# Sums compacted by DMA before their reciprocals, seven halved steps per half, the first context load on GpSimd's queue, and weight items inside the layer norms

## The chip, the cores and the metric

The kernel runs on one Trainium2 chip, the same program on all 8 cores, each core with one of the 8 sequences of the batch. Nothing is exchanged between cores. The metric is the device time in microseconds of the slowest core. Each core has TensorE (PE), VectorE (DVE), ScalarE (ACT) and GpSimd (POOL), and SyncE (SP), which here only issues DMAs.

## What is computed

A pre-norm block: attention with a squared-ReLU weighting in place of a softmax and a clipped relative position term, then a linear layer with ternary weights.

```python
def _layernorm(x, axis=-1, eps=1e-5):
    m = jnp.mean(x, axis=axis, keepdims=True)
    v = jnp.var(x, axis=axis, keepdims=True)
    return (x - m) / jnp.sqrt(v + eps)
...
        qkv = (iQ @ Wa.T + ba).reshape(b, s, 3, H, AD)
        scores = jnp.einsum('bhqd,bhkd->bhqk', q, k)
        rp = jnp.clip(pos[None, :] - pos[:, None], -K_REL, K_REL) + K_REL
        scores = scores + jnp.einsum('bhqd,qkd->bhqk', q, rel_emb[rp])
        t = jax.nn.relu(scores / 8 + sn_bias)
        t = t * t
        attn = t / (t.sum(-1, keepdims=True) + EPS)
        ctx = jnp.einsum('bhqk,bhkd->bhqd', attn, v)
        return ctx.transpose(0, 2, 1, 3).reshape(b, s, H * AD) @ Wo.T + bo
...
        w_ternary = ste_quantize(weight)      # clip(round(w / scale), -1, 1)
        scale = jnp.maximum(jnp.mean(jnp.abs(weight)), EPS)
        return jnp.einsum('bsi,oi->bso', x, w_ternary * scale)
...
    x = x + _L0_attn_ref(_layernorm(x, axis=-1), ...)
    x = x + _L0_ffn_ref(_layernorm(x, axis=-1), L0_ffn_weight)
```

(The two long lines of the reference are shortened here; S is 2048, D is 1024, 16 heads of 64.)

## The kernel before

Most products are done in bf16 with each operand split into a high and a low part, in two or three products per sum. The work has four stages.

**First stage.** `x` is worked off in 16 tiles of 128 rows. For tile t, DVE takes the statistics and normalizes (`first_norm`: `statistics`, `normalize`, `low_tile`), ACT makes the square root and the high part (`deviation`, `high_tile`), PE transposes the tile (`transposes`), ACT and DVE copy it out (`copy_high`, `copy_low`, L943), PE forms V (`v_tile`, `v_part`, L558), DVE adds the bias (`evac_v`), and GpSimd stores V to DRAM. In the loop over t, DVE does copy_low(t+1), first_norm(t+2), evac_v(t), in that order; PE needs the copies of tile t+1 when V of tile t is done. Every fourth tile PE also forms a quarter of Q and K of the first pair of heads (`proj`, L581). V of chunk t can be stored in two forms: as f32, or, where `halved_chunk(t)` says so, as two bf16 halves, which costs DVE three more instructions (L959 to L965).

In the same loop the 24 blocks (items) of the two other weights are prepared: items 0 to 7 take absolute sums of the feed-forward weight, 8 to 15 split the output weight in two (`high_wo` on ACT, then `prepare` on DVE, L1064), 16 to 23 make the ternary weight (L1073, L1075). `FIRST` says which items belong to which tile; where a tile has three, one stands ahead of copy_low (`early`), the others behind evac_v (`late`). An item is loaded by SP into one of two slots of `ws`, and its result goes from `ch` or `bl` to DRAM (`wprep`) on GpSimd's queue. The item two later uses the same slot and has to wait until that store has landed (semaphores `g_w`).

**Attention.** 8 pairs of heads, each with two halves of 1024 queries (hf = 0 to 15), each with 16 chunks of 128 keys: 256 steps s, c = s % 16. One step has two groups, b = 0 and 1, of 512 queries of both heads. For each group:

- PE: `scores(s, b)`, 6 matmuls (L630) into the bank sc[b]; near the diagonal also `differences` (L656, L663).
- ACT: `clip` (Relu, L1347) from sc[b] to a slot of `tb`, then `square` (L1356). A clip for which `by_vector(s, b)` holds is done on DVE (L1142) instead: five steps (c = 7, 9, 11, 13, 15) of each half of the last pair, b = 1.
- DVE: `add` (L1134; a copy, L1131, at c = 0) sums the squares over the chunks in `ac`.
- PE: `context(g)`. In full form 2 matmuls in f32 (L695). In a halved step (c = 6, 8, 10, 12, not in the last pair) 6 in bf16 (L684): high part of the square by both halves of V, and low part by the high half. The low part is made by DVE (`low_half`, L1122).

`tb` has 6 slots, three steps' worth: a clip waits for the contexts and the add of the step three before (`p_av`, `v_add`). PE works in pairs of steps: scores of an odd s, half of a projection of the next pair of heads (`between`, 12 matmuls, L581), scores of s+1, and then the four contexts of s-1 and s. In the last pair there is nothing to project.

At the end of a half, PE sums `ac` over the partitions (`row_sum`, L603) with a matrix of ones, so that each sum stands in 64 partitions; it waits for all adds of the half. DVE copies the sums to `rs` (`sum_out`, L1110), takes the reciprocals of the two halves of `rs` (L1148, c = 1 and 2), multiplies the context by them at c = 4 (L1153), and splits it into `ch` at c = 5 (L1158, L1161). GpSimd stores both parts to DRAM (`store_context`, L1423). Beside that, DVE has `split_q` and `split_k` after every fourth step (at ls % 4 == 3, where ls = s % 32), which wait for PE's projection, and `low_band`, `split_wk`, `split_wq` at other steps. GpSimd's queue holds, in the order of the code, for each pair p: the context of half 2p-1, then four band stores of pair p+1 (L1409 copies within `pt`, L1413 stores; they wait for steps 5, 9, 13 and 17 of pair p), then the context of half 2p.

**Output projection and feed-forward.** 16 tiles again: PE `wo_tile(t+2)` (L820), then `ffn_tile(t)` (L842); DVE `second_norm(t)`, then `result(t-1)`; SP loads x again, transposes the normalized tile by DMA (L511) and stores the output. The contexts come back in four loads into `kb` (`load_ctx`, L482, 1 MB high part and 1 MB low part), which SP issues; the first one stands in SP's queue behind all band loads of the last pair. The feed-forward sums go to the bank fp, those of the last tile to sc[1].

```python
        for t in range(NT):
            if t + 2 < NT:
                wo_tile(t + 2)
            ffn_tile(t)
```

## Time and profile before

| | |
|---|---|
| time, median of 3 runs | 1753.45 us (1752.72 to 1762.55) |
| profiled execution, its own time | 1756.13 us |
| span of its slowest core (core 6) | 1754.5 us; the other cores 1743.7 to 1751.7 |
| busy share of the span: PE, DVE, ACT, POOL | 96%, 78%, 64%, 8% |
| mean granted TensorE clock, core 6 | 0.991 |
| chain that ended last | PE 83%, DVE 6%, issue 5%, DMA 3%, ACT 2% |
| first score matmul, first step of the last pair, first matmul of the output projection | 268, 1329 and 1460 us from the start |

Times in rows are microseconds, unless marked ns. A row of the timeline has its start, its length, the engine, the line of the kernel, the operation, what it writes and reads, and in brackets how long the engine stood idle ahead of it and what it waited for; rows of the same kind that follow each other are merged (x4). A clock of 1.00 is 2.4 GHz, 0.50 is 1.2 GHz. SPq is SP's DMA queue.

### The profile page before, as it was taken

The numbers are of one execution on the slowest core, as the hardware profiler recorded it, in microseconds if no ns is written. First come the engines' busy times: TensorE is split into PE (matmuls) and PEld (weight loads), VectorE is DVE, ScalarE is ACT, GpSimd is POOL, SyncE is SP. The second block draws the span as 40 slices with busy tenths as digits, with TensorE's granted clock in tenths as the row PEclk, the third lists the DMA queues.
The fourth block names the chain that finished last, engine by engine and source line by source line (L and its number), as shares of the span: only waits on it lengthen the run. The fifth ranks groups of instructions, "written<-read, shape, count | busy, mean of one in ns | idle before, by whom it ended". The sixth has DMA issues, their size and how long they took to land.

```text
span 1754.5 us, 33139 instructions; the slowest of 8 cores (1743.7 to 1754.5 us)
## 1 busy us (share of the span) xinstructions
PE 1677.0 (96%) x11141; PEld 705.7 (40%) x11302; DVE 1360.9 (78%) x1470; ACT 1121.2 (64%) x1176; POOL 141.4 (8%) x138
## 2 busy tenths in 40 slices
PE   6988899999999999999999999999999998999997
PEld 3443444334434433443443344344333333444443
DVE  7657655898989889898988989889898895544544
ACT  3113116988988888888889888898888992000000
POOL 1011011100110010011001001100200000000000
PEclk9999999999999999999999999999999999999999
DMA  7466444211411421141141123113112415353432
GB/s 225 141 180 210 135 168 118 75 47 29 130 49 37 100 67 49 34 123 49 40 110 55 51 53 101 56 36 97 57 50 46 142 41 157 90 151 101 128 97 72
DMA packets 217494, 162.04 MB, mean 92 GB/s; under 512 B 148656, under 2 KB 189744, under 8 KB 217328
## 3 DMA queue, kind: packets, MB, share of 16 engines
q1 hardware_dynamic: 201120, 102.45, 23.4%
q0 software_dynamic: 15488, 56.76, 8.6%
q8 instruction: 95, 1.56, 0.4%
q10 hardware_dynamic: 720, 0.69, 0.1%
q14 instruction: 71, 0.58, 0.1%
HBM read 86.28 MB, written 65.14 MB: 86 GB/s over the span
## 4 chain that ended last, share of the span: by engine, by line
PE 83%; DVE 6%; issue 5%; DMA 3%; ACT 2%; POOL 0%; DVEq 0%; SPq 0%; ACTq 0%; POOLq 0%
PE sc L630 19%; PE fp L581 18%; PE av L695 17%; PE sc L820 9%; PE fp L842 5%; PE av L684 5%; PE sc L558 4%; PE fp L603 2%; PE sc L656 2%; DMA wprep<-bl 1%; DVE ac L1134 1%; ACT tb L1347 1%; DMA kb<-ctxlo 1%; PE fp L593 1%; PE sc L842 1%
## 5 line engine op out<-in xcount | busy, mean ns | idle before, releaser
L1347 ACT ACTIVATE tb<-sc,cst 128x1024 f32<-128x1024 f32 x502 | 532.5, 1111 | 162.0 <-PE sc L630 124.7
L1134 DVE TENSOR_TENSOR ac<-ac,tb 128x1024 f32<-128x1024 f32 x480 | 576.4, 1241 | 57.3 <-ACT tb L1356 56.6
L1356 ACT ACTIVATE tb<-tb 128x1024 f32<-128x1024 f32 x512 | 512.5, 1054 | 5.9
L630 PE MATMUL sc<-qb,kb 64*128 64x512 bf16 (+8 forms) x3792 | 381.0, 337 | 4.9 <-ACT tb L1347 4.7
L695 PE MATMUL av<-tb,vb 128*64 128x512 f32 x1600 | 373.0, 598 | 0.9
L581 PE MATMUL fp<-xnt,wh 128*128 128x512 bf16 x1421 | 326.1, 379 | 13.7 <-issue 7.8
L630 PEld LDWEIGHTS sc<-qb,kb 64*128 64x128 bf16 x3792 | 153.9, 94 | 271.4 <-issue 161.7
L581 PEld LDWEIGHTS fp<-xnt,wh 128*128 128x128 bf16 x1536 | 141.2, 97 | 177.5 <-issue 22.4
L695 PEld LDWEIGHTS av<-tb,vb 128*64 128x64 f32 x1600 | 105.7, 136 | 179.9 <-issue 167.2
L1247 ACT ACTIVATE st<-st,cst 128x1 f32<-128x1 f32 x32 | 9.4, 294 | 263.5 <-DVE st L866 263.5
L820 PE MATMUL sc<-xnt,kb 128*128 128x512 bf16 x752 | 168.4, 381 | 8.5 <-DMA kb<-ctxlo 7.6
L558 PE MATMUL sc<-kb,xnt 128*128 128x512 bf16 x496 | 137.6, 390 | 21.6 <-DVE xnt L943 18.0
L1122 DVE TENSOR_TENSOR tl<-tb 128x1024 bf16<-128x1024 f32 x112 | 138.6, 1237 | 3.3 <-ACT tb L1356 3.3
L820 PEld LDWEIGHTS sc<-xnt,kb 128*128 128x128 bf16 x768 | 75.4, 98 | 100.1 <-issue 10.8
L842 PE MATMUL fp<-xnt,qb 128*128 128x512 bf16 x471 | 105.6, 379 | 2.1 <-DVE vb L1224 1.6
L1148 DVE RECIPROCAL rs<-rs 128x512 f32<-128x512 f32 x32 | 107.0, 3345 | 0.0
L1409 POOL COPY pt<-pt 128x2032 bf16<-128x2032 bf16 x32 | 74.9, 2340 | 329.9 <-DVE pt L999 329.9
L1224 DVE SCALAR_TENSOR_TENSOR vb<-fp,cst,tb 128x1024 f32<-128x1024 f32 x15 | 19.2, 1283 | 90.0 <-PE fp L842 90.0
L558 PEld LDWEIGHTS sc<-kb,xnt 128*128 128x128 bf16 x512 | 49.7, 100 | 80.8 <-issue 28.3
L1253 ACT ACTIVATE ac<-tb 128x1024 bf16<-128x1024 f32 x32 | 33.8, 1057 | 70.1 <-DVE tb L887 70.1
L558 PE MATMUL sc<-vb,xnt 128*128 128x512 bf16 x252 | 77.1, 387 | 0.2
L1423 POOL DMA_DIRECT2D ctxhi<-ch x16 | 8.7, 546 | 819.7 <-DVE ch L1161 744.0
(110 smaller groups left out, 1176.8 us busy)
## 6 DMA issues: line engine op xcount, KB each, us to landing
banddram<-pt POOLq DMA_DIRECT2D x32, 1024.0 KB, 4.8
bl<-banddram SPq DMA_DIRECT2D x576, 32.0 KB, 2.3
cl<-banddram SPq DMA_DIRECT2D x576, 2.0 KB, 1.8
tb<-x SPq DMA_DIRECT2D x16, 512.0 KB, 5.5
ws<-wat SPq DMA_DIRECT2D x16, 512.0 KB, 6.9
ws<-wft SPq DMA_DIRECT2D x16, 512.0 KB, 5.1
vb<-vdram SPq DMA_DIRECT2D x8, 1024.0 KB, 6.0
ws<-x SPq DMA_DIRECT2D x16, 512.0 KB, 4.1
```

The source lines that it names most:

```text
L558: mm = e.matmul(SC[t % 2][:, n * 512:n * 512 + 512], X[:, xo + dc * 2048 + t * 128:xo + dc * 2048 + t * 128 + 128], w[:, wo + n * 512:wo + ...
L581: mm = e.matmul(FP[:, bank * 512:bank * 512 + 512], WH[:, wo:wo + 128], X[:, xo:xo + 512], start=(m == 0), stop=(m == 23))
L630: mm = e.matmul(bank[:, hh * 512 + c0 - q0:hh * 512 + c1 - q0], KB[hh * 64:hh * 64 + 64, ks:ks + 128], QB[hh * 64:hh * 64 + 64, qs + c0:qs ...
L684: mm = e.matmul(AV[hh * 64:hh * 64 + 64, b * 512:b * 512 + 512], VBB[:, vo:vo + 64], TL[:, b * 1024 + hh * 512:b * 1024 + hh * 512 + 512] ...
L695: mm = e.matmul(AV[hh * 64:hh * 64 + 64, b * 512:b * 512 + 512], VB[:, vo:vo + 64], TB[:, to:to + 512], start=(c == 0), stop=(c == 15), ti ...
L820: mm = e.matmul(SC[t % 2][:, n * 512:n * 512 + 512], KB[:, cs:cs + 128], X[:, ws:ws + 512], start=(dc == 0 and k == 0), stop=(dc == NDC - ...
L842: mm = e.matmul(bank[:, n * 512:n * 512 + 512], QB[:, xs:xs + 128], X[:, ws:ws + 512], start=(dc == 0 and k == 0), stop=(dc == NDC - 1 and ...
L1122: e.tensor_tensor(TL[:, b * 1024:b * 1024 + 1024], TB[:, to:to + 1024], THI[:, to:to + 1024, 1], ALU.subtract).then_inc(v_tl, 1)
L1134: e.tensor_tensor(acc, acc, tt, ALU.add).then_inc(v_add, 1)
L1148: e.reciprocal(RS[:, k * 512:k * 512 + 512], RS[:, k * 512:k * 512 + 512]).then_inc(v_rc, 1)
L1347: e.activation(out=TB[:, to:to + 1024], in_=SC[b][:, 0:1024], func=AF.Relu, bias=cc(SNB), scale=1.0).then_inc(a_re[b], 1)
L1356: e.activation(out=TB[:, to:to + 1024], in_=TB[:, to:to + 1024], func=AF.Square).then_inc(a_t, 1)
```

## The change

1. **Reciprocals on compact data.** After `sum_out`, GpSimd issues two DMAs (`spread_sums`) that bring the 1024 sums of each head from one partition of `rs` to 64 partitions of a small buffer `rc`, 16 per partition. DVE takes one reciprocal of 128x16 (at c = 1); GpSimd writes it to DRAM and loads it back over all of `rs` (`return_recips`). The product with the context stays at c = 4, the split moves to c = 5 and 6. For the half that ends in the middle of a pair, the fourth band store stands between the two on GpSimd's queue.
2. **No copy at c = 0.** The first add, at c = 1, adds two slots of `tb` (L1183 in the changed kernel). The slot of c = 0 is free only after that.
3. **Seven halved steps** in each half, c = 2, 4, ..., 14, rather than four, again not in the last pair. V of these chunks is stored in halves.
4. **Last pair:** DVE does nine clips of b = 1 in each half (c = 3, 5, 7, 8, 9, 11, 12, 13, 15) rather than five.
5. **First context load** on GpSimd's queue, right behind the store of half 14, with a semaphore of its own.
6. **Tail:** the feed-forward sums of tile 14 go to sc[0] rather than fp, so PE need not wait for result(13); SP stores tile 13 after the transposes of tile 15.
7. **Items:** four slots for the raw weights (two in `qb`), loaded four ahead; `ITEMS` in place of `FIRST`; the first item of a tile stands inside first_norm(t+2), between `normalize` and `low_tile` on DVE and between `deviation` and `high_tile` on ACT; none stands ahead of copy_low; the scratch of the ternary items is in `tl`, not in `bl`.

The main parts of the diff:

```diff
@@ sizes and rules @@
-    return b == 1 and s // 32 == NPAIR - 1 and s % 16 >= 7 and s % 2 == 1
+    return b == 1 and s // 32 == NPAIR - 1 and s % 16 in (3, 5, 7, 8, 9, 11, 12, 13, 15)
...
-    return c in (6, 8, 10, 12)
+    return c in (2, 4, 6, 8, 10, 12, 14)
+def added(g):
+    c, b = g // 2 % 16, g % 2
+    return g // 32 * 30 + 2 * max(c - 1, 0) + b + 1
...
-    FIRST = (0, 3, 6, 8, 11, 14, 16, 18, 19, 21, 22, 24)
...
+    ITEMS = {3: range(0, 4), 4: range(4, 5), 5: range(5, 7), 6: range(7, 8), 7: range(8, 11),
+             8: range(11, 12), 9: range(12, 14), 10: range(14, 15), 11: range(15, 18),
+             12: range(18, 19), 13: range(19, 22), 14: range(22, 24)}
+    def inside(t):
+        return ITEMS.get(t, range(0))[:1]
     def late(t):
-        return items(t)[len(early(t)):]
+        return ITEMS.get(t, range(0))[1:]
+    def raw(n):
+        return (WS[:, 0:1024], WS[:, 1024:2048], RAW[:, 0:1024], RAW[:, 1024:2048])[n % 4]
@@ SP @@
-        for b in range(2):
-            e.wait_ge(p_sc[b], NSTEP - 32)
-        e.wait_ge(g_c[0], 32 * 8)
-        load_ctx(0)
         e.wait_ge(p_av, NG - 64)
...
         for t in range(NT + 1):
-            if t >= 2:
+            if t >= 2 and t != NT - 1:
                 e.wait_ge(v_o, t - 1)
+                if t == NT:
+                    store_out(t - 3, 0, D)
                 store_out(t - 2, 0, D)
@@ PE, ffn_tile @@
-            elif t < NT - 1:
+            elif t < NT - 2:
                 e.wait_ge(v_o, t)
             else:
-                e.wait_ge(v_x1, NT)
-            bank = SC[1] if t == NT - 1 else FP
+                e.wait_ge(v_x1, t + 1)
+            bank = last_bank(t)
@@ DVE @@
             normalize(x_in(t), x_normed(t), t, lns, a_sd, lnb)
+            for n in inside(t - 2):
+                prepare(n)
             low_tile(x_normed(t), t, a_hi, v_lo)
...
-            for n in early(t):
-                prepare(n)
...
         def add(g):
...
-            if c == 0:
-                e.tensor_copy(out=acc, in_=tt).then_inc(v_add, 1)
+            if c == 1:
+                e.tensor_tensor(acc, first, tt, ALU.add).then_inc(v_add, 1)
...
         def normalize_context(hf, k):
-            if k < 2:
-                e.wait_ge(v_f, u_s(hf, k) + 1)
-                e.reciprocal(RS[:, k * 512:k * 512 + 512],
-                             RS[:, k * 512:k * 512 + 512]).then_inc(v_rc, 1)
+            if k == 1:
+                e.wait_ge(c_rc, 32 * (hf + 1))
+                e.reciprocal(RC[:, 16:32], RC[:, 0:16]).then_inc(v_rc, 1)
             if k == 2:
-                e.wait_ge(v_rc, 2 * hf + 2)
+                e.wait_ge(c_rs, 16 * (hf + 1))
...
-            if hf >= 0 and s % 16 in (1, 2, 4, 5):
-                normalize_context(hf, (1, 2, 4, 5).index(s % 16))
-                if s % 16 == 5:
-                    normalize_context(hf, 4)
+            if hf >= 0 and s % 16 in (1, 4, 5, 6):
+                normalize_context(hf, {1: 1, 4: 2, 5: 3, 6: 4}[s % 16])
@@ GpSimd @@
+        def spread_sums(hf):
+            e.wait_ge(v_f, u_s(hf, 1) + 1)
+            for hh in range(2):
+                e.dma_start(out=RC[hh * 64:hh * 64 + 64, 0:16],
+                            in_=RS[hh * 64:hh * 64 + 1, 0:1024]).then_inc(c_rc, 16)
+        def return_recips(hf):
+            e.wait_ge(v_rc, hf + 1)
+            e.dma_start(out=bass.AP(rc_d.tensor, 0, [[16, NP], [1, 16]]), in_=RC[:, 16:32]
+                        ).then_inc(g_rc, 16)
+            e.wait_ge(g_rc, 16 * (hf + 1))
+            e.dma_start(out=RS[:], in_=bass.AP(rc_d.tensor, 0, [[1024, 2], [0, 64], [1, 1024]])
+                        ).then_inc(c_rs, 16)
...
             if p < NPAIR - 1:
-                for i in range(4):
-                    store_band(p + 1, i)
+                store_band(p + 1, 1)
+                store_band(p + 1, 2)
+            spread_sums(2 * p)
+            if p < NPAIR - 1:
+                store_band(p + 1, 3)
+            return_recips(2 * p)
             store_context(2 * p)
+        for b in range(2):
+            e.wait_ge(p_sc[b], NSTEP - 32)
+        e.wait_ge(g_c[0], 32 * 8)
+        for part, src in enumerate((ch_d, cl_d)):
+            e.dma_start(
+                out=KB[:, part * 4096:part * 4096 + 4096].rearrange("p (a b) -> p a b", a=8),
+                in_=bass.AP(src.tensor, 0, [[S, NP], [S * NP, 8], [1, 512]])).then_inc(c_c0, 16)
```

How the order on the engines moves, at three places. First DVE, from the end of the first half of a pair to the start of the next step but two; before (L1110 is sum_out, L1131 the copy, L1134 an add, L999 low_band, L984 and L985 the start of split_k):

```order
L1134 TENSOR_TENSOR ac<-ac,tb 128x1024 x2
L1110 TENSOR_SCALAR rs<-fp 128x512
L1131 COPY ac<-tb 128x1024
L1110 TENSOR_SCALAR rs<-fp 128x512
L1131 COPY ac<-tb 128x1024
L1134 TENSOR_TENSOR ac<-ac,tb 128x1024 x2
L999 TENSOR_TENSOR pt<-fp,pt 128x8x33
L1148 RECIPROCAL rs<-rs 128x512
L1134 TENSOR_TENSOR ac<-ac,tb 128x1024 x2
L1148 RECIPROCAL rs<-rs 128x512
L984 TENSOR_SCALAR kb<-fp,cst 128x512
```

And now, at the same place (L1158 is sum_out, L1183 the first add, L1186 an add, L1043 low_band, L1170 low_half, L1028 split_k):

```order
L1186 TENSOR_TENSOR ac<-ac,tb 128x1024 x2
L1158 TENSOR_SCALAR rs<-fp 128x512 x2
L1183 TENSOR_TENSOR ac<-tb 128x1024 x2
L1043 TENSOR_TENSOR pt<-fp,pt 128x8x33
L1200 RECIPROCAL rc<-rc 128x16
L1170 TENSOR_TENSOR tl<-tb 128x1024
L1186 TENSOR_TENSOR ac<-ac,tb 128x1024
L1170 TENSOR_TENSOR tl<-tb 128x1024
L1186 TENSOR_TENSOR ac<-ac,tb 128x1024
L1028 TENSOR_SCALAR kb<-fp,cst 128x512
```

The two copies and the two long reciprocals are gone, a short reciprocal and the two low halves of c = 2 have come. Second GpSimd, in attention, one pair; before (L1413 stores a band, L1409 is the copy ahead of it, L1423 stores a context):

```order
L1409 COPY pt<-pt 128x16x127
L1413 DMA banddram<-pt 128x4x1024
L1423 DMA ctxhi<-ch 128x1024
L1423 DMA ctxlo<-ch 128x1024
L1423 DMA ctxhi<-ch 128x1024
L1423 DMA ctxlo<-ch 128x1024
```

And now, from the third band store of a pair on (L1459 and L1463 are copy and store of a band, L1480 spread_sums, L1486 and L1489 return_recips, L1473 the context):

```order
L1459 COPY pt<-pt 128x16x127
L1463 DMA banddram<-pt 128x4x1024
L1480 DMA rc<-rs 64x1x16 x2
L1459 COPY pt<-pt 128x16x127
L1463 DMA banddram<-pt 128x4x1024
L1486 DMA recips<-rc 128x16
L1489 DMA rs<-recips 128x1x1024
L1473 DMA ctxhi<-ch 128x1024
L1473 DMA ctxlo<-ch 128x1024
```

Three waits have come into the queue, and the return of the reciprocals stands behind a band store. Third DVE in the first stage; before, between the V of tile 9 and the statistics of tile 12 (L952 is evac_v, L1073 and L1075 one ternary item, L943 copy_low):

```order
L952 TENSOR_TENSOR rs<-sc,tb 128x1024
L1073 TENSOR_SCALAR bl<-ws,cst 128x1024
L1075 SCALAR_TENSOR_TENSOR ch<-ws,cst,bl 128x1024
L1073 TENSOR_SCALAR bl<-ws,cst 128x1024
L1075 SCALAR_TENSOR_TENSOR ch<-ws,cst,bl 128x1024
L943 COPY xnt<-av 128x8x128
```

And now, within the norm of tile 12 (L922 ends normalize, L1108 is item 14, L928 low_tile, L1003 to L1009 the V of tile 10 in halves, L981 copy_low):

```order
L922 TENSOR_SCALAR tb<-tb,st 128x1024
L1108 TENSOR_TENSOR ch<-qb,ch 128x1024
L928 TENSOR_TENSOR ac<-tb,ac 128x1024
L1003 TENSOR_TENSOR tl<-sc,tb 128x1024
L1006 COPY cx<-tl 128x128
L1007 CAST cx<-tl 128x7x128
L1009 TENSOR_TENSOR cx<-tl,cx 128x7x128
L981 COPY xnt<-av 128x8x128
```

Items no longer stand between an evacuation and the next copy_low at this tile, but the evacuation has three more instructions.

## Rows read from the trace of the kernel before

**Rows 1.** busy us of PE, PEld, DVE, ACT, POOL, granted clock, DMA, by stage

```profile
100.00:268.00 168.00, 147.94 (x771) 70.17 (x784) 106.42 (x162) 29.43 (x36) 21.96 (x31) 0.96 0.55 177
268.00:1329.00 1061.00, 1043.11 (x7762) 425.42 (x7870) 936.35 (x872) 922.75 (x951) 104.62 (x84) 1.00 0.24 66
1329.00:1453.00 124.00, 119.01 (x864) 40.43 (x862) 105.68 (x91) 118.68 (x122) 2.15 (x4) 1.00 0.32 84
1460.00:1472.00 12.00, 11.61 (x49) 5.01 (x50) 1.22 (x1) 0.00 (x0) 0.00 (x0) 0.87 0.81 264
```

**Rows 2.** the timeline of PE (start, length, what), two of its stretches

```profile
563.92 0.64 PE L684 MATMUL av<-tb,vb 128*64 128x512 bf16 x4
565.28 1.88 PE L695 MATMUL av<-tb,vb 128*64 128x512 f32 x8
...
584.80 3.65 PE L695 MATMUL av<-tb,vb 128*64 128x512 f32 x16
...
588.39 1.48 PE L630 MATMUL sc<-qb,kb 64*128 64x368 bf16 x18
```

**Rows 3.** the page, costliest groups: name, count | busy us, mean ns | idle before

```profile
L1122 DVE TENSOR_TENSOR tl<-tb 128x1024 bf16<-128x1024 f32 x112 | 138.6, 1237 | 3.3 <-ACT tb L1356 3.3
L1134 DVE TENSOR_TENSOR ac<-ac,tb 128x1024 f32<-128x1024 f32 x480 | 576.4, 1241 | 57.3 <-ACT tb L1356 56.6
L1148 DVE RECIPROCAL rs<-rs 128x512 f32<-128x512 f32 x32 | 107.0, 3345 | 0.0
L1409 POOL COPY pt<-pt 128x2032 bf16<-128x2032 bf16 x32 | 74.9, 2340 | 329.9 <-DVE pt L999 329.9
```

**Rows 4.** the eight instructions of L936: ns min, median, max; first and last start

```profile
L936 DVE TENSOR_TENSOR wh<-ws,wh x8: 1225/2707/2710, 47.6 to 1231.9; 128x1024 bf16<-128x1024 f32 x8
```

**Rows 5.** timeline at the end of a second half, DVE, then PE

```profile
571.55 0.75 DVE L984 TENSOR_SCALAR kb<-fp,cst 128x512 bf16<-128x512 f32 x1 [2.67 <-PE fp L581]
...
574.39 2.35 DVE L1134 TENSOR_TENSOR ac<-ac,tb 128x1024 f32<-128x1024 f32 x2
...
576.99 1.94 PE L603 MATMUL fp<-ac,one 128*64 128x512 f32 x8 [0.31 <-DVE ac L1134]
```

**Rows 6.** the timeline of ACT in the last pair

```profile
1386.37 2.10 ACT L1347 ACTIVATE tb<-sc,cst 128x1024 f32<-128x1024 f32 x2
...
1390.25 1.11 ACT L1347 ACTIVATE tb<-sc,cst 128x1024 f32<-128x1024 f32 x1
...
1393.36 2.10 ACT L1347 ACTIVATE tb<-sc,cst 128x1024 f32<-128x1024 f32 x2
```

**Rows 7.** timeline from the last stored context to the out-projection

```profile
1423.88 0.54 POOL L1423 DMA_DIRECT2D ctxlo<-ch  x1
...
1448.02 0.57 SPq L482 DMA_DIRECT2D kb<-ctxlo  x1
...
1460.39 11.64 PE L820 MATMUL sc<-xnt,kb 128*128 128x512 bf16 x47 [7.56 <-DMA kb<-ctxlo]
```

**Rows 8.** what PE waited for (us, times, longest), and the timeline of one such wait

```profile
PE sc L558 <- DVE xnt L943: 18.0, 5, 5.9
...
182.36 0.75 DVE L1073 TENSOR_SCALAR bl<-ws,cst 128x1024 bf16<-128x1024 f32 x1 [6.61 <-DMA wprep<-bl]
...
187.41 1.01 PE L558 MATMUL sc<-kb,xnt 128*128 128x512 bf16 x2 [5.88 <-DVE xnt L943]
```

**Rows 9.** the timeline of PE at the last two tiles

```profile
1729.42 7.07 PE L842 MATMUL fp<-xnt,qb 128*128 128x512 bf16 x32 [1.61 <-DVE vb L1224]
...
1742.37 8.84 PE L842 MATMUL sc<-xnt,qb 128*128 128x512 bf16 x31 [5.89 <-DMA qb<-ac]
```

**Rows 10.** the page's DMA issues: count, KB of each, us to landing

```profile
banddram<-pt POOLq DMA_DIRECT2D x32, 1024.0 KB, 4.8
vdram<-rs POOLq DMA_DIRECT2D x8, 512.0 KB, 3.2
ctxhi<-ch POOLq DMA_DIRECT2D x16, 256.0 KB, 2.5
```

More of the change, by code:

```diff
@@ L233, in build @@
     c_b = [sem(f"c_b{i}") for i in range(4)]
-    c_ws = [sem("c_ws0"), sem("c_ws1")]
+    c_ws = [sem(f"c_ws{i}") for i in range(4)]
     c_wp = sem("c_wp")
@@ L396, in sync_program, with load_tile @@
         load_slice(1, D, c_wk)
-        for t in range(3, NT + 4):
-            if 3 < t < NT:
-                lns, lnb = ln_sem(t - 3)
-                e.wait_ge(lns, lnb + 9)
-                load_x(t)
-            for n in items(t - 4):
-                load_item(n)
-        e.wait_ge(v_pr, 23)
+        def load_tile(t):
+            lns, lnb = ln_sem(t - 3)
+            e.wait_ge(lns, lnb + 9)
+            load_x(t)
+        for t in range(4, 7):
+            load_tile(t)
+        for n in (2, 3, 0, 1):
+            load_item(n)
+        for t in range(2, NT):
+            if t + 5 < NT:
+                load_tile(t + 5)
+            for n in range(24):
+                if n in inside(t) or n in late(t):
+                    load_item(n + 4)
+        e.wait_ge(v_pr, 21)
         load_slice(0, 128, c_wq)
-        e.wait_ge(v_pr, 24)
+        e.wait_ge(v_pr, 22)
         load_slice(1, D + 128, c_wk)
@@ L958, in evac_v @@
             full = TLF[:, 0:896].rearrange("p (a b) -> p a b", a=7)
+            done = [i for u in range(t) for i in ITEMS.get(u, ())]
+            if t + 2 < NT:
+                done.extend(inside(t))
+            if done:
+                e.wait_ge(v_pr, done[-1] + 1)
             e.tensor_tensor(TLF[:, 0:1024], SC[t % 2][:, 0:1024], bias,
@@ L1095, in vector_program @@
             evac_v(t)
+            if t + 2 >= NT:
+                if halved_chunk(t):
+                    e.wait_ge(v_v, t + 1)
+                for n in inside(t):
+                    prepare(n)
             if t % 4 == 3:
@@ L1157, in normalize_context @@
                     e.wait_ge(g_c[(hf - 1) % 2], 32 * ((hf - 1) // 2 + 1))
+                else:
+                    for i in range(2):
+                        e.wait_ge(g_w[i], 16 * 8)
                 e.tensor_copy(out=CH[:, 0:1024], in_=CX[:]).then_inc(v_ch, 1)
@@ L1256, in x_normed, with high_wo @@
             return TB[:, XNO + t % 2 * 1024:XNO + t % 2 * 1024 + 1024]
+        def high_wo(n):
+            if 8 <= n < 16:
+                e.wait_ge(c_ws[n % 4], 16 * (n // 4 + 1))
+                if n >= 10:
+                    e.wait_ge(g_w[n % 2], 16 * ((n - 8) // 2))
+                e.activation(out=stage(n)[:, 0:1024], in_=raw(n),
+                             func=AF.Identity).then_inc(a_wo, 1)
         def first_norm(t):
@@ L1260, in first_norm @@
             deviation(t, lns, a_sd, lnb)
+            for n in inside(t - 2):
+                high_wo(n)
             if t >= 2:
@@ L1431, in gpsimd_program @@
                 store_band(0, t // 4 - 1)
-            for n in items(t):
+            for n in ITEMS.get(t, ()):
                 if n >= 8:
```

78 lines of the change are left out of this document (45 added, 33 removed).

## The prediction

> **What bounds the kernel now.** I read the busy time by stage first [rows 1]. In attention with projections (268 to 1329 us) PE is busy 1043.1 of 1061.0 us, at full clock; DVE has 936 and ACT 923, so PE is the bound there and both helpers are close behind it (88 and 87%). In the last pair (1329 to 1453) ACT is busy 118.7 of 124.0: without projections PE has less to do, and ACT is the bound, though PE reads 119.0 (waiting for an operand it is partly shown as busy). In the first stage PE has 148 of 168 us at a clock of 0.96, so there time is lost in waits. The list of PE's waits [rows 8] says on whom: 18.0 us on copy_low, five times, up to 5.9 us. The seam between attention and the output projection has one wait of 7.56 us for the context load [rows 7]. After it PE runs without a gap up to the last two tiles [rows 9].
>
> **The change part by part.** The sum is made against the profiled execution's own 1756.1 us, which is 2.7 us over the median of the runs (1753.45).
>
> *Halved steps.* Two halved groups take 565.28 - 563.92 = 1.36 us, 0.68 each; four full ones take 588.39 - 584.80 = 3.59 us, 0.90 each [rows 2]. So a group that is halved gives PE 0.22 us. Three more steps in each of 14 halves, two groups each, are 84 groups: 18.5 us if PE can use all of it. It can't at c = 14 of a second half. There the row sum already waits 0.31 us for DVE's adds, and these are late because DVE had idled 2.67 us for PE's projection and then did split_k (571.55 to 574.39) ahead of the two adds [rows 5]. PE reaching the row sum 0.44 us sooner only waits longer. The two low halves of c = 14 fit in those 2.67 us (2 x 1.24 = 2.48, [rows 3]), so nothing is lost there either, just not won. That takes 14 groups away: 70 x 0.22 = 15.4 us. Bounds: 18.5 and, if DVE can't carry it, 0.
>
> Can DVE carry it? It gets 84 low halves of 1.24 us, 104 us. It loses, in this stage, 26 of the 32 reciprocals of 3.35 us (87 us) and the copies of c = 0, one instruction per group and half, which the c = 1 add absorbs [rows 3]; a copy isn't shown in those rows, and between nothing and an add's 1.24 us I take half, 0.6 x 28 = 17 us. A reciprocal of 128x16 in place of 128x512 I bound by 0 and 3.35 us; by size a 32nd, so 0.2. DVE's total so stays where it is (104 - 87 - 17 + 3 = 3 us more). What changes is where the load lies: steps of 4 adds and low halves (5 us by [rows 3]) alternate with light ones, where a step of PE lasts 1061 / 224 = 4.7 us. `tb` holds three steps, so a backlog of a few microseconds is carried. I take it as hidden. If that cover is gone, the price is the first DVE rival below.
>
> A thing that speaks against it: GpSimd's copy of 2.34 us follows each low_band [rows 3], and L936, which reads two operands from SBUF and on all pairs but the first follows low_band directly, takes 2.71 us in the median where its shortest takes 1.23 [rows 4]. The new low halves at c = 14 and c = 2 stand near such copies (steps 13 and 17). At most one instruction per copy is stretched by 1.5 us, which DVE's 125 free microseconds of this stage take up.
> The Trainium skill ("GPSIMD Engine Reference", § 1. Specifications) says that GpSimd's SBUF interfaces are shared with VectorE, with contention for instructions in a two-port mode or with two SBUF inputs; low_half has two SBUF inputs, and [rows 4] agree with that rule. By it the stretching would grow with the number of such instructions beside a copy; it is the reason why the DVE rival has the chance that it has.
>
> *Sums and reciprocals through GpSimd.* The multiplication at c = 4 now waits for a chain: two small DMAs, the short reciprocal at c = 1, a write of 8 KB, a load of 512 KB. From the traced DMAs [rows 10]: the write 2.5 us like the context's, or 4.8 if it queues behind the band store issued just ahead of it, the load 3.2 us or, doubled, 6.4; GpSimd ahead of that has a copy of 2.3 us and the band's issue. That is 8 to 16 us from the reciprocal, and three steps are 14 us, plus the adds of step 4. I expect no wait or one of a few us, and DVE waiting there delays PE only once three steps of `tb` are used up. Cost 0; worst in a rival below. The product, the split and the store come one step later than before, far ahead of the next evacuation (c = 0 of the next half).
>
> *Last pair.* In this stage an ordinary step of ACT takes 1390.25 - 1386.37 = 3.88 us, one whose second clip is DVE's 1393.36 - 1390.25 = 3.11 [rows 6]: 0.77 less. Eight more such steps (18 rather than 10): 6.2 us. PE's own step is 1.4 for scores and 1.8 for two full contexts, 3.2 [rows 2], so PE and ACT come out level (9 x 3.11 + 7 x 3.88 = 55 us for ACT in a half, 16 x 3.2 + 3 = 54 for PE, and some more near the diagonal). Level engines wait for each other, but DVE is also freed of four reciprocals (13.4 us) that stood ahead of adds. I take 6; bounds 2 and 8.
>
> *First context load.* The store of half 14 is issued by 1424.4, yet SP, working through its band loads, issues the load at 1448; PE waits 7.56 us for it until 1460.4 [rows 7], and then runs at 0.87 of the clock for 12 us, which costs 1.6 us more [rows 1]. On GpSimd's queue the load is issued when the store has landed, some 2.5 us after its issue [rows 10], so 15 us or more ahead of need even with a step's delay and a faster last pair. What is late next is ACT's clip of the last step, which is where the wait began. Gain 7.6 + 1.6 = 9.2; bounds 7 and 9.2.
>
> *Tail.* PE saves the 1.61 us wait ahead of tile 14, but tile 15 waits for its transposes (5.89 us, [rows 9]), and these hang on second_norm(15) on DVE, which is still ordered behind result(13). The wait becomes 7.5 and nothing is gained. SP's store of tile 13 moves behind the transposes, which were not waiting for it. 0; bounds -2 and +2 by what the clock does after the longer wait (1.61 us more idle time ahead of the last tile).
>
> *Items.* The waits of [rows 8] come from a ternary or split item that stands before copy_low on DVE and waits for an earlier store to land: 6.61 us at 182.36, then PE 5.88 us at 187.41. In the new table an item inside a norm stands where DVE would wait for ACT's high part (about an instruction's time), and the heavy tiles t = 7 and 11 are those where PE has a projection to do; t = 4, 8, 12 have one item only. Walking through the tiles with a store issued right behind the V store, most slots are free when asked for. The one I find late is item 21 (t = 13), which waits for the store of item 19, issued after the V of tile 13: a wait of some 4 us on DVE, perhaps 2 us on PE. All of this stage's copy_low waits are 18.0 us, and the clock of 0.96 over 168 us is another 6.7: 24.7 at best. The three extra halved evacuations cost DVE three short instructions each, about 2.5 us by half sizes of 1.24 [rows 3], on tiles without late items, which leaves DVE little air. I take 15; bounds 5 and 24.7.
>
> Sum: 15.4 + 6 + 9.2 + 0 + 15 = 45.6. 1756.1 - 45.6 = 1710.5, and set against the median of the runs 1753.45 - 45.6 = 1707.9. I say 1708 us.
>
> **The rivals.**
>
> *First stage and last pair give little.* For it: the items keep their chain of stores, slot by slot, DVE has more to do in the first stage, and three engines become level in the last pair. Against it: the longest waits are visibly of the kind removed. Then only the halved steps, the context load and 3 us are left, 27.6 us: 1726. Chance 0.17.
>
> *DVE becomes the bound in the halves.* For it: 88% busy, steps of 5 us against 4.7, stretching beside GpSimd's copies. Against it: its total hardly rises. Then the 15.4 us of PE are not used, and the rest stands: 1723. It would show as PE waiting for L1347, and L1347 for L1186. Chance 0.12.
>
> *Everything pays in full:* 18.5 + 8 + 9.2 + 24.7 = 60.4, 1693. Chance 0.07.
>
> *The change doesn't do what it says*, a halved step at c = 2 or 14 taking as long as a full one, since PE waits at its start: for that nothing in [rows 2] speaks; it leaves 1723 too, and is counted with the DVE rival.
>
> *Slower: the round trip of the reciprocals reaches PE.* One mechanism, on GpSimd's queue and at DVE's multiplication at c = 4. DVE does its adds in order behind that wait; free are the three steps (14 us) and some 5 us of `tb`, 19 in all. Each microsecond above that costs 14, once per half. From 19 + 45.6 / 14 = 22.3 us on the kernel is slower than before; at 24 us it would be 70 - 45.6 = 24 slower, 1778. By [rows 10] the chain is 8 to 16.
> The Trainium skill ("DMA: Bandwidth & Descriptors", § Anatomy of one DMA — SWDGE (gpsimd) path) puts the fixed cost of one such DMA at about 2.0 us; three in a row would be 6 us by it, an estimate, and the landing of 2.5 us in [rows 10] agrees with it. It doesn't come near the point from which this rival decides. Chance 0.04.
>
> **How the numbers follow.** The forecast has 0.60 and its own range is 1699 to 1719. A run here can tell about 1% (17.5 us) from no change. Faster by over 1% is below 1735.9: forecast, both smaller gains and the full one, less the cases in which two of them fall together, 0.93. Within 1%: 0.04. Slower by over 1%: 0.03. The range for 8 in 10 goes from 1696, just above the case in which everything pays, to 1727, with both partial cases in it.
>
> **What would show it right or wrong.** Halved: the four contexts that PE does after the scores of c = 4 (those of c = 2 and 3) take 0.44 us less, and a pair of heads 15.4 / 7 = 2.2 us less; PE's wait at the row sum (L603) larger, by about 0.4 us at second halves. Last pair: from the first step to the last some 118 us rather than 124, ACT still over 93% busy. Seam: no DMA wait at wo_tile(0), clock 1.00. First stage: PE's waits for copy_low under 5 us in sum, first scores at about 253 us rather than 268. Tail: the wait for the transposes about 7.5 us. Reciprocals: no DVE wait for `rs` worth naming. Wrong would be: DVE waiting for `rs` by several us in each half, ACT's clips waiting for DVE's adds, or a first stage as long as before.

## The result, and the profile after

The change made the kernel slower: 1817.98 us median of 4 runs (1816.8 to 1836.54) against 1754.26 us (1752.72 to 1762.55) on the same chip, a ratio of 1.0378 [1.0304, 1.0452]. The forecast was 1708 us, the range 1696 to 1727. The profiled execution took 1817.54 us.

To see where the time went, the execution is cut at three instructions of PE: the first score matmul, the first step of the last pair, and the last step of attention. Each part is the median over the eight cores, in us, worked out from the start times in the traces. The length of a step, here and below, is the time from the start of its scores to the start of the next step's, as the median over the cores and the seven pairs. The experiments' parts stand beside it, for later. Executions in which the cores of a die ran at a much lower clock are left out of all comparisons; the one of 1836.54 us, where two cores did, is in the ratio.

| kernel | to the first scores | seven pairs with projections | last pair (31 steps) | from its last step to the end |
|---|---|---|---|---|
| before | 262.7 | 1060.8 | 120.1 | 305.1 |
| after | 249.7 | 1136.0 | 129.8 | 296.7 |
| split_load | 248.7 | 1056.0 | 119.1 | 297.1 |
| late_product | 249.4 | 1112.6 | 125.2 | 309.5 |
| six_halved | 248.8 | 1047.5 | 120.6 | 297.2 |
| old_clips | 248.9 | 1055.9 | 121.9 | 296.1 |
| items_late | 267.1 | 1056.3 | 118.9 | 296.6 |
| norm_first | 249.6 | 1047.5 | 119.2 | 287.0 |
| norm_first_long | 249.6 | 1098.7 | 123.3 | 287.0 |

So the first stage and the seam win about what was forecast (13.0 and 8.4 us), and attention loses 75.2 + 9.7 = 85 us. Nearly all of it is in two places of a pair: the PE steps c = 7 and 8 of the first half take 7.94 and 6.69 us, and c = 8 of the second 9.16 (before: 4.27, 4.75, 4.83). Summed over the seven pairs that is 24, 19 and 31 us. Beside them the first steps of both halves lose 8 us, and the halved steps give some 12 back.

Of the page after: the chain of waits, two of the costliest groups, and the DMA issues (the first of those stood in [rows 10]):

```profile
PE 50%; SPq 17%; DVE 11%; issue 11%; DMA 6%; ACT 4%; POOL 0%; DVEq 0%; ACTq 0%; POOLq 0%
...
L1204 DVE TENSOR_TENSOR cx<-cx,rs 128x1024 f32<-128x1024 f32 x16 | 19.6, 1226 | 85.3 <-DMA rs<-recips 85.3
L717 PE MATMUL av<-tb,vb 128*64 128x512 bf16 x784 | 127.6, 404 | 25.4 <-DVE tl L1170 25.0
...
banddram<-pt POOLq DMA_DIRECT2D x32, 1024.0 KB, 5.1
...
ws<-wat SPq DMA_DIRECT2D x16, 512.0 KB, 11.4
vb<-vdram SPq DMA_DIRECT2D x8, 1024.0 KB, 15.8
rs<-recips POOLq DMA_DIRECT2D x16, 512.0 KB, 14.6
```

PE held 83% of the chain before and has 50% now; SP's queue has 17%, where it had none. DVE waits 85.3 us for the load of the reciprocals, in each of 16 halves. Landing times of before for `ws<-wat` and `vb<-vdram` were 6.9 and 6.0 us. PE's waits after:

```profile
PE sc L689 <- DMA cl<-banddram: 35.7, 12, 6.0
PE av L717 <- DVE tl L1170: 25.0, 18, 3.7
PE fp L636 <- DVE ac L1186: 13.2, 15, 1.3
PE fp L737 <- DVE idb L1050: 10.2, 1, 10.2
PE sc L877 <- DMA qb<-ac: 7.2, 1, 7.2
PE sc L591 <- DVE xnt L981: 6.1, 3, 2.4
```

The last row is the one of [rows 8], 18.0 us before: the items hold up `copy_low` much less. The first two are new, and the third, the row sum's wait for the last adds, had 3.5 us in before. The windows of the stages (the columns of [rows 1]):

```profile
100.00:268.00 168.00, 159.66 (x930) 76.80 (x929) 114.09 (x175) 42.07 (x50) 24.89 (x33) 0.99 0.58 178
268.00:1329.00 1061.00, 997.10 (x7455) 407.08 (x7454) 878.00 (x854) 860.98 (x887) 126.68 (x131) 0.97 0.25 68
```

PE is no longer the bound in attention: 997 us busy of 1061, at a granted clock of 0.97 where it had 1.00, since it stops in every half. One round trip on the timeline (start, length, engine), GpSimd, SP's queue, DVE and PE in this order:

```profile
586.60 0.55 POOL L1486 DMA_DIRECT2D recips<-rc  x1 [5.64 <-DVE rc L1200]
588.86 0.83 POOL L1489 DMA_DIRECT2D rs<-recips  x1 [1.71 <-DMA recips<-rc]
...
591.46 0.62 SPq L445 DMA_DIRECT2D vb<-vdram  x1
592.17 9.33 SPq L389 DMA_DIRECT2D ws<-wat  x1
601.60 5.56 SPq L457 DMA_DIRECT2D bl<-banddram  x4
607.20 1.96 SPq L465 DMA_DIRECT2D cl<-banddram  x4
...
605.08 1.23 DVE L1204 TENSOR_TENSOR cx<-cx,rs 128x1024 f32<-128x1024 f32 x1 [3.04 <-DMA rs<-recips]
606.23 2.35 DVE L1186 TENSOR_TENSOR ac<-ac,tb 128x1024 f32<-128x1024 f32 x2
...
606.72 1.48 PE L663 MATMUL sc<-qb,kb 64*128 64x512 bf16 x18
610.45 0.28 PE L689 MATMUL sc<-idb,bl 128*128 128x64 bf16 x4 [2.25 <-DMA cl<-banddram]
```

The chain from GpSimd's write to DVE's product takes 605.08 - 586.60 = 18.5 us, 16.2 of them the load. Meanwhile SP's issue of the weight load stands for 9.33 us on its queue (1.6 us at this place in before), the band loads queued behind it come late, and PE waits for a band. The load as a whole, and a window in the middle of another one:

```profile
L1489 POOL DMA_DIRECT2D rs<-recips x16: 811/826/832, 346.2 to 1551.3; - x16
...
  DVE cx L1204: 85.3, 16
...
DMA to landing us min/median/max: 12.7/14.6/18.6
```

```profile
DMA packets 77, 0.32 MB, mean 53 GB/s; under 512 B 0, under 2 KB 0, under 8 KB 77
...
q0 software_dynamic: 77, 0.32, 12.8%
```

In these 6 us (679 to 685) nothing but the load runs: 77 packets of 4 KB, 12.8% of 16 engines, which is two engines (2/16 = 12.5%), and 53 GB/s. 128 rows at 77 per 6 us are 10 us; that the rest of the shortest landing, 12.7 us, is start and end is my reading.

The seam has no wait left: PE's out-projection follows the last context at once, and [rows 7] had 7.56 us there. At the tail the transposes are waited for by 7.24 us (5.89 in [rows 9]):

```profile
1521.18 1.94 PE L728 MATMUL av<-tb,vb 128*64 128x512 f32 x8
1523.05 10.53 PE L855 MATMUL sc<-xnt,kb 128*128 128x512 bf16 x48
...
1803.51 9.17 PE L877 MATMUL sc<-xnt,qb 128*128 128x512 bf16 x32 [7.24 <-DMA qb<-ac]
```

### The profile page after: what moved, and what is told of

Same layout as the page of the kernel before. It is cut to its first block, busy times and chain, and to the rows that moved or that the text cites. A ratio compares the mean times of both kernels' runs of the same rounds, so it can differ in the third digit from the quotient of the medians.

```text
span 1816.0 us, 33986 instructions; the slowest of 8 cores (1801.8 to 1816.0 us)
## 1 busy us (share of the span) xinstructions
PE 1703.2 (94%) x11470; PEld 719.0 (40%) x11470; DVE 1357.8 (75%) x1523; ACT 1117.7 (62%) x1168; POOL 177.6 (10%) x204
## 3 DMA queue, kind: packets, MB, share of 16 engines
q0 software_dynamic: 34208, 67.57, 10.2%
## 4 chain that ended last, share of the span: by engine, by line
PE 50%; SPq 17%; DVE 11%; issue 11%; DMA 6%; ACT 4%; POOL 0%; DVEq 0%; ACTq 0%; POOLq 0%
PE sc L855 9%; SPq L457 8%; PE fp L614 8%; PE sc L663 8%; PE av L728 7%; PE sc L591 6%; DVE ac L1186 5%; SPq L465 5%; PE fp L877 5%; PE av L717 3%; SPq L389 3%; DMA rs<-recips 2%; ACT tb L1406 2%; DMA cl<-banddram 2%; DVE tl L1170 2%
## 5 line engine op out<-in xcount | busy, mean ns | idle before, releaser
L1186 DVE TENSOR_TENSOR ac<-ac,tb 128x1024 f32<-128x1024 f32 x448 | 532.3, 1217 | 3.5 <-ACT tb L1406 3.4
L1406 ACT ACTIVATE tb<-tb 128x1024 f32<-128x1024 f32 x512 | 513.3, 1054 | 19.0 <-DVE tb L1194 12.5
L614 PE MATMUL fp<-xnt,wh 128*128 128x512 bf16 x1536 | 359.2, 386 | 1.5 <-DVE kb L1034 1.5
L728 PE MATMUL av<-tb,vb 128*64 128x512 f32 x1264 | 313.3, 621 | 0.3
L1170 DVE TENSOR_TENSOR tl<-tb 128x1024 bf16<-128x1024 f32 x196 | 257.2, 1312 | 40.4 <-ACT tb L1406 20.4
L717 PE MATMUL av<-tb,vb 128*64 128x512 bf16 x784 | 127.6, 404 | 25.4 <-DVE tl L1170 25.0
L728 PEld LDWEIGHTS av<-tb,vb 128*64 128x64 f32 x1264 | 89.8, 141 | 135.8 <-issue 117.7
L1459 POOL COPY pt<-pt 128x2032 bf16<-128x2032 bf16 x32 | 68.5, 2139 | 376.2 <-DVE pt L1043 376.2
L877 PE MATMUL fp<-xnt,qb 128*128 128x512 bf16 x448 | 99.0, 379 | 0.0
L1183 DVE TENSOR_TENSOR ac<-tb 128x1024 f32<-128x1024 f32 x32 | 37.8, 1222 | 64.2 <-ACT tb L1406 64.2
L1204 DVE TENSOR_TENSOR cx<-cx,rs 128x1024 f32<-128x1024 f32 x16 | 19.6, 1226 | 85.3 <-DMA rs<-recips 85.3
L717 PE MATMUL av<-tl,vb 128*64 128x512 bf16 x392 | 78.1, 391 | 0.0
## 6 DMA issues: line engine op xcount, KB each, us to landing
ws<-wat SPq DMA_DIRECT2D x16, 512.0 KB, 11.4
vb<-vdram SPq DMA_DIRECT2D x8, 1024.0 KB, 15.8
rs<-recips POOLq DMA_DIRECT2D x16, 512.0 KB, 14.6
```

What stands on the lines that cost most here:

```text
L614: mm = e.matmul(FP[:, bank * 512:bank * 512 + 512], WH[:, wo:wo + 128], X[:, xo:xo + 512], start=(m == 0), stop=(m == 23))
L717: mm = e.matmul(AV[hh * 64:hh * 64 + 64, b * 512:b * 512 + 512], VBB[:, vo:vo + 64], TL[:, b * 1024 + hh * 512:b * 1024 + hh * 512 + 512] ...
L728: mm = e.matmul(AV[hh * 64:hh * 64 + 64, b * 512:b * 512 + 512], VB[:, vo:vo + 64], TB[:, to:to + 512], start=(c == 0), stop=(c == 15), ti ...
L877: mm = e.matmul(bank[:, n * 512:n * 512 + 512], QB[:, xs:xs + 128], X[:, ws:ws + 512], start=(dc == 0 and k == 0), stop=(dc == NDC - 1 and ...
L1170: e.tensor_tensor(TL[:, b * 1024:b * 1024 + 1024], TB[:, to:to + 1024], THI[:, to:to + 1024, 1], ALU.subtract).then_inc(v_tl, 1)
L1186: e.tensor_tensor(acc, acc, tt, ALU.add).then_inc(v_add, 1)
```

## The experiments

The theory from this reading (A): the load of 512 KB is written with an outer dimension of two, its 128 rows go to two DMA engines, and this one DMA is the loss, by DVE's wait and by what it holds up on SP's queue. Rivals: all rows read the same two rows of DRAM (B); the round trip itself is too long whatever its load; or the rest of the change loses.

**split_load.** The change with the load as two DMAs of 64 rows.

```diff
-            e.dma_start(out=RS[:], in_=bass.AP(rc_d.tensor, 0, [[1024, 2], [0, 64], [1, 1024]])
-                        ).then_inc(c_rs, 16)
+            for hh in range(2):
+                e.dma_start(out=RS[hh * 64:hh * 64 + 64, :],
+                            in_=bass.AP(rc_d.tensor, hh * 1024, [[0, 64], [1, 1024]])
+                            ).then_inc(c_rs, 16)
```

> The changed kernel with the load of the reciprocals (128 rows of 4 KB) issued as two DMAs of 64 rows, one per head; same addresses are read, same bytes. Theory A (the load's outer dimension of 2 hands all 128 rows to two of the 16 DMA engines, 64 rows of 0.159 us each in a row): landing falls from 14.6 us to 3 to 5 us, DVE's wait for rs (85.3 us in sum) to under 10, PE's wait for cl (35.7 us) to under 3, and the time to 1705 to 1720 us. Rival B (64 rows read the same 4 KB of DRAM, and that is what is slow): landing stays at 13 to 15 us and the time at 1810 to 1825. Rival C (three fixed DMA costs in a row are the loss): landing may fall, but DVE still waits about 5 us per half, time 1790 to 1815.

Measured: 1725.59 and 1728.23 us (before on this chip 1751.83 to 1753.43), some 90 us less than the change, by an edit of one DMA. That is more than the 1705 to 1720 expected; what is missing is found below. Its DMA issues:

```profile
ws<-wat SPq DMA_DIRECT2D x16, 512.0 KB, 7.6
vb<-vdram SPq DMA_DIRECT2D x8, 1024.0 KB, 7.8
rs<-recips POOLq DMA_DIRECT2D x32, 256.0 KB, 4.1
```

The load lands in 4.1 us, and SP's loads, which weren't touched, take 7.8 and 7.6 instead of 15.8 and 11.4. No wait of DVE for `rs` is left, so a round trip that is too long whatever its load is ruled out too. The issue that stood for 9.33 us takes 2.61, and at most 4.0 in attention. The clock is 1.00 again:

```profile
268.00:1329.00 1061.00, 1045.08 (x8092) 430.39 (x8090) 937.59 (x922) 927.50 (x955) 169.41 (x153) 1.00 0.27 72
```

**distinct_rows.** The same form of load from 128 different rows (of V, so that the context is multiplied by other numbers).

```diff
-            e.dma_start(out=RS[:], in_=bass.AP(rc_d.tensor, 0, [[1024, 2], [0, 64], [1, 1024]])
+            e.dma_start(out=RS[:], in_=bass.AP(v_d.tensor, 0, [[131072, 2], [1024, 64], [1, 1024]])
```

> The changed kernel with the load of the reciprocals reading 128 different rows of V from DRAM instead, in the same form (outer dimension 2, 64 rows each); the contexts are so multiplied by other numbers than the reciprocals. Theory A (two engines): landing stays at 12 to 16 us, 12 to 13 rows per us, time 1805 to 1825. Rival B (the same 4 KB read 64 times): landing falls to 3 to 5 us and the time to about 1710.

Measured, one execution: 1815.85 us, as slow as the change.

```profile
rs<-vdram POOLq DMA_DIRECT2D x16, 512.0 KB, 14.2
```

B falls: it isn't that the rows are the same.

**late_product.** The change with the slow load, but the product at c = 8, so that DVE has no need of the reciprocals when they are still under way.

```diff
-            if hf >= 0 and s % 16 in (1, 4, 5, 6):
-                normalize_context(hf, {1: 1, 4: 2, 5: 3, 6: 4}[s % 16])
+            if hf >= 0 and s % 16 in (1, 8, 9, 10):
+                normalize_context(hf, {1: 1, 8: 2, 9: 3, 10: 4}[s % 16])
```

> The changed kernel with the product by the reciprocals at c = 8 rather than 4 and the split at c = 9 and 10; the slow load is unchanged. If the loss is DVE standing in front of the product: its wait for rs goes from 85 us to under 5, and what stays is PE's wait for the band loads that land late behind the slow load (35.7 us): time 1735 to 1765. If the loss is mostly the DMA engines being held (band loads, V and weight slices late): DVE's wait goes, PE's waits stay or grow, time 1780 to 1815.

Measured, one execution: 1801.89 us, 16 us less than the change. DVE waits for the reciprocals once, 8.5 us, yet the landings stay:

```profile
ws<-wat SPq DMA_DIRECT2D x16, 512.0 KB, 12.3
vb<-vdram SPq DMA_DIRECT2D x8, 1024.0 KB, 16.1
rs<-recips POOLq DMA_DIRECT2D x16, 512.0 KB, 14.3
...
PE sc L689 <- DMA cl<-banddram: 36.8, 7, 7.0
```

The table shows that 1112.6 - 1056.0 = 57 us of the 80 in the seven pairs stay without DVE's wait. The steps c = 8 are back at 4.75 and 4.83 us, so those 50 us of the change hung on DVE's wait. The step c = 7 of the first half has grown to 11.30 (the band loads) and now costs 39 us over the seven pairs. The later product costs something of its own, too: 10 us in the steps c = 14, where neither the change nor split_load loses anything, and at the seam, where 309.5 stands in place of 296.7 and PE waits 11.0 us for the context.

**recips_only and recips_split_only.** Before, with the round trip of the reciprocals alone, the load in one DMA and in two.

```diff
+            if k == 1:
+                e.wait_ge(c_rc, 32 * (hf + 1))
+                e.reciprocal(RC[:, 16:32], RC[:, 0:16]).then_inc(v_rc, 1)
             if k == 2:
-                e.wait_ge(v_rc, 2 * hf + 2)
+                e.wait_ge(c_rs, 16 * (hf + 1))
...
-            if hf >= 0 and s % 16 in (1, 2, 4, 5):
+            if hf >= 0 and s % 16 in (1, 4, 5, 6):
```

> The kernel before with the compact reciprocals alone (two small DMAs, short reciprocal, return by DRAM, product at c = 4, split at 5 and 6), nothing else of the change; four halved steps. If the return of the reciprocals alone makes the loss: 1754 + 70 to 105 us, so 1825 to 1860, less 2 to 10 us that the missing long reciprocals may give back: 1815 to 1855. If the loss needs the three more halved steps (DVE too full to make the wait good): 1755 to 1780.

> The kernel before with the compact reciprocals alone (as recips_only, 1822 to 1824 us), the load split in two. Theory A (the two engines were all of that loss): 1750 to 1755 us, equal to before, since DVE's long reciprocals were hidden beside PE. Rival: 1740 to 1748, if they were not quite hidden; or over 1765, if something else in the round trip costs.

Measured: 1.0402 [1.0377, 1.0427] (1823.79 and 1822.12 us) with one DMA, 1.0015 [0.9987, 1.0043] (1752.61 us, the median of ten) with two. DVE's wait in the first, and the load in the second:

```profile
DVE cx L1157 <- DMA rs<-recips: 109.5, 16, 8.6
...
rs<-recips POOLq DMA_DIRECT2D x32, 256.0 KB, 4.0
```

The form of one load is worth 70 us by itself, and the round trip with a fast load neither gains nor costs anything in before.

**six_halved.** split_load with c = 14 not halved.

```diff
-    return c in (2, 4, 6, 8, 10, 12, 14)
+    return c in (2, 4, 6, 8, 10, 12)
```

> The changed kernel with the load split (as in the run split_load, 1725.6 to 1728.2 us) and c = 14 no longer halved. Theory A: halving c = 14 fills DVE just ahead of the row sum, so the half ends later by more than PE saves: the step at ls = 16 goes from 7.8 back to about 6.7 us, that at ls = 0 from 7.7 to about 7.5; per pair 1.3 us less, 7 pairs 9 us, time 1716 to 1719. Rival B: the row sum waits for split_q and split_k and not for the low halves; then the steps get 0.42 us longer with no shorter wait and the time is 1729 to 1733.

Measured: 1718.71 us, 0.981 [0.9793, 0.9827]; 8 us less than split_load. The seven pairs take 1047.5 against 1056.0. In split_load a pair's first step takes 7.69 us and the first of its second half 7.82; here 7.49 and 6.70, as before. Over the seven pairs the first of these is worth 1 us and the second 7: the loss is at the end of the first half of a pair. The reason, on the timeline of split_load there, GpSimd, DVE, then PE:

```profile
624.14 2.94 POOL L1459 COPY pt<-pt 128x2032 bf16<-128x2032 bf16 x1 [15.36 <-DVE pt L1043]
...
624.12 1.22 DVE L1170 TENSOR_TENSOR tl<-tb 128x1024 bf16<-128x1024 f32 x1
625.26 2.90 DVE L1186 TENSOR_TENSOR ac<-ac,tb 128x1024 f32<-128x1024 f32 x1
628.08 1.21 DVE L1170 TENSOR_TENSOR tl<-tb 128x1024 bf16<-128x1024 f32 x1
629.22 1.21 DVE L1186 TENSOR_TENSOR ac<-ac,tb 128x1024 f32<-128x1024 f32 x1
630.35 0.74 DVE L1017 TENSOR_SCALAR qb<-fp,cst 128x512 bf16<-128x512 f32 x1
...
634.46 1.94 PE L636 MATMUL fp<-ac,one 128*64 128x512 f32 x8 [1.31 <-DVE ac L1186]
```

The two low halves of c = 14 (2.4 us) stand ahead of its adds, DVE has no gap to hide them in, the add beside GpSimd's copy takes 2.90 us where others take 1.21, and PE's row sum waits 1.31 us for the last add. In before the row sum at this place doesn't wait:

```profile
501.20 1.89 PE L603 MATMUL fp<-ac,one 128*64 128x512 f32 x8
```

**old_clips.** split_load with before's five clips per half in the last pair (`s % 16 >= 7 and s % 2 == 1`).

> As split_load, with DVE's clips of the last pair as before (five in each half). Theory A (PE is the bound of the last pair as soon as a few clips are moved): 1 to 3 us more than split_load. Rival B (ACT is the bound): 6 us more.

Measured: 1729.61, 1729.68 and 1730.81 us, 0.9875 [0.9855, 0.9894], some 3 us more than split_load; the last pair has 121.9 against 119.1. With nine clips that part is 118.9 to 120.6 in the runs of the table that have the fast load, so the difference is 1 to 3 us.

**items_late.** split_load with every item behind `evac_v` and none inside a norm.

```diff
     def inside(t):
-        return ITEMS.get(t, range(0))[:1]
+        return range(0)
     def late(t):
-        return ITEMS.get(t, range(0))[1:]
+        return ITEMS.get(t, range(0))
...
+            if late(t) and halved_chunk(t):
+                e.wait_ge(v_v, t + 1)
```

> As split_load, with every item of the first stage behind the evacuation of V and none inside a norm. Theory A (the place beside ACT's high part is what hides them): the first scores start 5 to 12 us later than split_load's 247 to 251 us, time 1731 to 1740. Rival B (four raw slots and the new table do it): within 3 us of split_load, 1724 to 1731.

Measured: 1745.19, 1741.7 and 1744.1 us, 0.9952 [0.9935, 0.9968]: slower than expected. The first scores come at 267.1 against 248.7 us, and PE's wait for `copy_low` is back:

```profile
PE sc L591 <- DVE xnt L981: 16.7, 6, 6.0
```

**norm_first.** six_halved with second_norm(15) ahead of result(13) on DVE.

```diff
-            if 1 <= t < NT - 1:
+            if 1 <= t < NT - 2:
                 result(t - 1, 0, D)
+        result(NT - 3, 0, D)
         result(NT - 2, 0, D)
```

> As six_halved, and on DVE second_norm(15) stands ahead of result(13). Theory A: the wait for the transposes of tile 15 hangs on DVE's wait for the feed-forward of tile 13; with the norm first, the transposes land before PE ends tile 14, the wait of 6 to 7.5 us and the half clock after it (about 2 us) go: 7 to 9 us less than six_halved. Rival B: the transposes are bound by SP's queue and by PE's use of the other slot of qb, and only 1 to 3 us are won.

Measured: 1709.49, 1709.7 and 1706.62 us, 0.975 [0.9727, 0.9773]: the fastest of all, 9 to 12 us below six_halved (7 to 9 expected), 2.5% below before. The timeline of PE at its end (tile 14, then tile 15), without the 7.24 us wait:

```profile
1683.74 7.07 PE L877 MATMUL fp<-xnt,qb 128*128 128x512 bf16 x32
1690.65 9.66 PE L877 MATMUL sc<-xnt,qb 128*128 128x512 bf16 x44
```

**norm_first_long and old_recips.** norm_first, and the change itself, with before's long reciprocals on DVE and no round trip.

```diff
-            if k == 1:
-                e.wait_ge(c_rc, 32 * (hf + 1))
-                e.reciprocal(RC[:, 16:32], RC[:, 0:16]).then_inc(v_rc, 1)
+            if k < 2:
+                e.wait_ge(v_f, u_s(hf, k) + 1)
+                e.reciprocal(RS[:, k * 512:k * 512 + 512],
+                             RS[:, k * 512:k * 512 + 512]).then_inc(v_rc, 1)
```

> As norm_first (1707 to 1710 us), but with the reciprocals as before the change: two long ones on DVE at c = 1 and 2, product at c = 4, nothing sent through GpSimd. Theory A (long reciprocals and the halved steps c = 2 and 4 don't fit on DVE together; the round trip is what makes room): the low halves of c = 2 and 4 come late, PE waits 1 to 3 us in each of 14 halves, 1720 to 1745 us. Rival B (tb's three steps carry DVE's backlog): 1705 to 1712, and the round trip of the reciprocals is worth nothing.

> The changed kernel with seven halved steps and without the round trip, reciprocals as before. Theory A as for norm_first_long: 15 to 40 us more than split_load's 1725 to 1728, so 1740 to 1765. Rival B: 1722 to 1730.

Measured: 1763.44 us, 1.0067 [1.0052, 1.0082], and 1779.73 us, 1.0158 [1.0141, 1.0175]. Both lose more than expected: norm_first_long is 54 us over norm_first. Its steps c = 8 take 7.54 and 5.73 us (norm_first: 4.75 and 4.83), c = 6 of second halves 6.76 (4.57), since PE waits for low halves that stand behind the reciprocals. With c = 12 of first and c = 10 of second halves these steps hold all of the 51 us that the seven pairs lose; the last pair loses 4 more:

```profile
PE av L717 <- DVE tl L1170: 39.7, 36, 3.1
```

## Why the prediction was wrong

*The step that failed* is "Cost 0" for the sums and reciprocals through GpSimd, and in it one term: "the load 3.2 us or, doubled, 6.4". It measured 14.6 (12.7 to 18.6). The size was taken from other rows of 512 KB and less [rows 10], and those ran much faster than two engines do (512 KB in 3.2 us are 164 GB/s, against 53 here); the pattern of this one, two groups of 64 rows, wasn't looked at. With a load of 4.1 or 4.0 us (split_load, recips_split_only) no wait for `rs` is left, and in before the round trip costs nothing.

*The slower rival* had the right place (GpSimd's queue, the product at c = 4) and a chance of 0.04. But it wasn't complete. Counted as the prediction does, from the short reciprocal, the chain took 18.5 to 24.1 us in the attention with projections (median 21.3, 13 halves of each core), mostly under its tipping point of 22.3 us. That the slow load nevertheless cost some 90 us has two reasons. That "the three steps (14 us) and some 5 us of `tb`" are free was too much: in split_load, where nothing waits, DVE comes to the product 16.2 to 16.6 us after the reciprocal, and all above that is a wait, 85.3 us in sum. `tb` is then no cover for a halved step, whose context needs a low half that DVE makes after the product: PE waits 25.0 us for low halves. And the rival left out the other queues: the slow load holds up SP's loads, and PE waits for bands. In the change the steps behind DVE's wait (c = 8) cost 50 us and those with the late band (c = 7) 24; with DVE's wait gone (late_product) the band alone costs 39. The parts can't be added up exactly, as each hides some of the other.

*Halved steps:* for c = 2 and 4 right. Four PE steps of a pair are 0.42 us shorter (5.35 to 4.93, 5.26 to 4.84, 4.99 to 4.57 twice), two groups of 0.21 each, and six_halved has 1060.8 - 1047.5 = 13.3 us, where 56 groups of 0.22 are 12.3. For c = 14 wrong: 14 groups of first halves were to bring 3.1 us and those of second halves nothing ("nothing is lost there either, just not won"); they cost 7 and 1 us. At second halves the cover named, 2.67 us of idle DVE [rows 5], is used up by the other low halves. At first halves, where nearly all of the loss is, the prediction looked for no cover. Some 1.5 us that one instruction loses beside GpSimd's copy, [rows 4] and the add of 2.90 us here, was priced as DVE's free time, and at the end of a half there is none. The Trainium skill ("GPSIMD Engine Reference", § 1. Specifications) says that GpSimd's SBUF interfaces are shared with VectorE, with contention for instructions that have two SBUF inputs. The add of 2.90 us agrees with it; in split_load other adds lie inside a copy of 7.88 us and take 1.22, so that there the copy seems to be what waits.

*DVE can carry it:* right for c = 2 and 4, and more depended on it than the "(87 us)" of the prediction says: with the long reciprocals left in, six halved steps make it 54 us slower (norm_first_long), while four halved steps hide them fully (recips_split_only against before). Compaction is worth nothing alone and 54 us under the halved steps.

*Last pair:* 6 us forecast, 1.0 measured (120.1 to 119.1), outside its bounds of 2 and 8. (The 124 us of the prediction have the last step in them, the 120.1 don't.) The nine clips bring 1 to 3 (old_clips). Most of PE's steps take 3.3 to 4.0 us with nine clips, where the prediction had 3.2, and PE is busy 113.6 of 119.0 us against 109.4 of ACT, so PE is now the bound, near to the rival in which "three engines become level". One loss is new: before has no wait for a band here, and the profiled executions of split_load, six_halved and norm_first have one of 1.0, 3.0 and 2.0 us. It falls some us behind the two 1 MB context loads that GpSimd now issues in this stage (at 1408.85 and 1409.74 in split_load). No run moves these loads alone, so that they are the cause is not shown.

*First context load:* 9.2 forecast, 8.0 measured (305.1 to 297.1), in its bounds. *Tail:* 0, as forecast, and for the reason given: PE's wait became 7.24 us (forecast 7.5), and norm_first, which moves second_norm(15) ahead of result(13), takes it away and wins 10.2 us.

*Items:* 15 forecast, 14.0 measured (262.7 to 248.7), PE's waits for `copy_low` 6.1 us in the change and 7.9 in split_load (forecast under 5), first scores at 250 (253). items_late shows that 18.4 us hang on where the items stand. That is 4 more than was won over before, so the other parts of this stage, among them the extra halved evacuations, may lose about 4; no run takes them apart.

The parts of split_load make the sum: 14.0 + 4.8 + 1.0 + 8.0 = 27.8 against 45.6 forecast; what is missing is mostly c = 14 and the last pair. Its 1725.59 and 1728.23 us lie about the upper end of the range, 1727. norm_first comes near the forecast of 1708 us, but by another sum: without c = 14 and with an order on DVE that the change doesn't have.

What stays open: whether it is the outer dimension of the pattern or the shape of the two sides together that deals the rows to engines (only the one form and its split were run); how much of the lost steps is the lower clock behind each stop and how much the stop itself; and whether the early context load is what delays the bands of the last pair.
